# Last layer norm and router inside the second dense pass; the second experts' first bias on DVE, the Gelu after ACT's copies

### Which function is being tuned?

```python
def _layernorm(x, axis=-1, eps=1e-05):
    m = jnp.mean(x, axis=axis, keepdims=True)
    v = jnp.var(x, axis=axis, keepdims=True)
    return (x - m) / jnp.sqrt(v + eps)

def _L1_gnn_ref(X, edge_index, W_root, W_neigh, b):      # n = 3125 rows, 50000 edges
    ...
    H = jax.nn.relu(X @ W_root + neigh_mean @ W_neigh + b)
    diffs = jnp.abs(H[row] - H[col]) ** P                # P = 2
    gg = jax.ops.segment_sum(diffs, row, num_segments=n) / denom
    return jnp.tanh(gg)

def _moe(tokens, router_w, w1, b1, w2, b2):              # 8 experts, top 2, 256 wide
    logits = tokens @ router_w.T
    probs = jax.nn.softmax(logits, axis=-1)
    rw, re = jax.lax.top_k(probs, TOP_K)
    rw = rw / jnp.maximum(rw.sum(-1, keepdims=True), 1e-12)
    combine = jnp.zeros((N, E), tokens.dtype).at[jnp.arange(N)[:, None], re].set(rw)
    out = tokens
    for e in range(E):
        h = jax.nn.gelu(tokens @ w1[e] + b1[e], approximate=False)
        y = h @ w2[e] + b2[e]
        out = out + combine[:, e:e + 1] * y
    return out

x = x + _L0_gnn_ref(_layernorm(x, axis=-1), ...)
x = x + _L0_ffn_ref(_layernorm(x, axis=-1)[None], ...)[0]
x = x + _L1_gnn_ref(_layernorm(x, axis=-1), edge_index, L1_gnn_W_root, L1_gnn_W_neigh, L1_gnn_b)
x = x + _L1_ffn_ref(_layernorm(x, axis=-1)[None], ...)[0]
```

### What was edited?

`NORM_ENDS` splits the 25 tiles into groups (0-4, 5-9, 10-14, 15-19, 20-23, 24). After the last tile of a group DVE takes its statistics, normalises it and adds the normalised rows to x; ACT takes the square root of the group's variances. TensorE turns and routes the ready tiles ("units") at given steps c inside later tiles of the pass, in four PSUM banks and four buffers of hT in turn; the store of the normalised rows is issued between the link loads. Tile 24 alone is turned and routed after the pass. In the second experts the bias product is gone from TensorE: DVE adds the bias from PSUM into `hid`, and ACT applies Gelu in place, after its copies of the turned rows of slot k+1 and of the turned hidden rows of slot k-1. `bias0` moves into a part of hT (left out below, with the lines that only rename it).

```diff
--- before.py
+++ after.py
...
 ONE = 2047
 EQUAL = 32 * 32 * 32
 NPART = 3
+NORM_ENDS = (5, 10, 15, 20, 24, T)
 ADDS_EARLY = 9
 LAG = 2 * GB
...
         rw = sb("rw", [P, 2, 2, X])
         wc = sb("wc", [P, NBASES])
-        bias0 = sb("bias0", [P, D])
         gidx = sb("gidx", [P, KS], I32)
         lists = sb("lists", [P, 2 * KS], I32)
...
         cnt = sb("cnt", [P, 4, T])
         cnt_i = sb("cnt_i", [P, T], I32)
-        hT = sb("hT", [P, 2, 2, P])
+        hT = sb("hT", [P, 4, 2, P])
+        bias0 = hT[:, 2, :, :].rearrange("p k d -> p (k d)")
         gates = sb("gates", [P, TOPK, T])
         tops = sb("tops", [P, 2, T])
...
             sem, "xs_turned xsT_in h_mm act_out hid_out hid_turned hidT_act hidT_dve y_mm y_out".split())
         ys_stored = [sem("ys_stored0"), sem("ys_stored1")]
+        biased = sem("biased")
         back = [sem(f"back{g}") for g in range(CM // TG)]
         combined, root_mm, root_out, pre_out, h_out = map(
...
             q, n, groups = (t - PERM_FROM) * 4 + g, CP // PB, (T - PERM_FROM) * 4
             return q * n // groups, (q + 1) * n // groups
+        def router_units(t):
+            if t < T - 4:
+                return [(t - 6, 3, 10)] if t >= 6 else []
+            if t < T - 1:
+                u = 2 * t - 27
+                return [(u + j, 3 + 10 * j, 10 + 10 * j) for j in range(2) if u + j < NORM_ENDS[3]]
+            return [(NORM_ENDS[3] + j, 16 + j, 21 + j) for j in range(4)]
+        def turned_at(u):
+            return ps[:, (6, 7, 2, 3)[u % 4], 0:D]
         def pairs(eng, body):
...
             sp.dma_start(bias1, a["bias1"].to_broadcast([P, D])).then_inc(wl_in, 16)
             sp.wait_ge(links_added, 16 * C)
+            def store_group(g):
+                t0, t1 = (0, *NORM_ENDS)[g:g + 2]
+                sp.wait_ge(normed, 3 * T + t1)
+                sp.dma_start(hn_tables[1][t0 * P:t1 * P, :].rearrange("(t p) d -> p t d", p=P), hn[:, t0:t1, :]
+                             ).then_inc(hn_stored[1], 16)
             for n in range(2 * T):
                 if n >= 2:
                     sp.wait_ge(links_turned, n - 1)
                 t = n % T
+                if n > T and t - 4 in NORM_ENDS:
+                    store_group(NORM_ENDS.index(t - 4))
                 sp.dma_start(links_f[:, n % 2, :], links[t * A_TILE:(t + 1) * A_TILE, :].rearrange("(p c) o -> p (c o)", p=P)
                              ).then_inc(links_in[n % 2], 16)
+            store_group(NORM_ENDS.index(24))
             sp.wait_ge(dense_mm, 2 * T)
             for k in range(2):
...
                                  a[name][:, k * P:(k + 1) * P, :].rearrange("e c h -> c e h")).then_inc(e1_in, 16)
                 sp.dma_start(e1b[:, k, :], a[f"e1b{k + 1}"].to_broadcast([P, X * D])).then_inc(e1_in, 16)
-            store_table(hn_tables[1], hn, normed, 3 * T, hn_stored[1])
+            store_group(len(NORM_ENDS) - 1)
             load_results(1)
             for t in range(0, T, TG):
...
                 g = l * KM
                 pool.wait_ge(tokens_placed, l + 1)
-                pool.wait_ge(hn_stored[l], 16 * T // TG)
+                pool.wait_ge(hn_stored[l], 16 * (len(NORM_ENDS) if l else T // TG))
                 def tokens_in(k):
...
                 def slot(k, j, last=False):
-                    hold("act", act, h_mm, k + (g + 1))
                     if l == 0:
+                        hold("act", act, h_mm, k + 1)
                         hold("act", act, hid_turned, k)
                         act.activation(hid.rearrange("p (b h) -> p b h", b=2), ps[:, 0:2, 0:HH], ACT.Silu
                                        ).then_inc(act_out, 1)
-                    else:
-                        hold("act", act, hid_turned, k + (g - 1))
-                        act.activation(hid[:, j * D:(j + 1) * D], ps[:, j, 0:D], ACT.Gelu).then_inc(hid_out, 1)
                     if not last:
                         xsT_copy(k + 1, 1 - j)
                     if l == 0:
                         hidT_copy(k, j)
-                    elif not isinstance(k, int) or k:
-                        hidT_copy(k - 1, 1 - j)
+                    else:
+                        if not isinstance(k, int) or k:
+                            hidT_copy(k - 1, 1 - j)
+                        hold("act", act, biased, k + 1)
+                        act.activation(hid[:, j * D:(j + 1) * D], hid[:, j * D:(j + 1) * D], ACT.Gelu).then_inc(hid_out, 1)
                 def hidT_copy(k, j):
...
                 second(2, T - 1, 0)
+            def std_group(g):
+                ts = slice(*(0, *NORM_ENDS)[g:g + 2])
+                act.wait_ge(var_out, 4 + g)
+                act.activation(rstd[:, ts], rstd[:, ts], ACT.Sqrt).then_inc(std_out, 1)
+            def turn_unit(u):
+                act.wait_ge(turned, 3 * T + u + 1)
+                if u >= 4:
+                    act.wait_ge(routed, T + u - 3)
+                act.copy(hT[:, u % 4, :, :].rearrange("p k d -> p (k d)"), turned_at(u)).then_inc(turned_in, 1)
             def tanh_parts():
                 for t in range(T):
+                    if t in NORM_ENDS:
+                        std_group(NORM_ENDS.index(t))
                     if t + 1 < T:
                         turn_links(T + t + 1)
+                    for u, _, _ in router_units(t):
+                        turn_unit(u)
                     act.wait_ge(gg_out, t + 1)
                     act.activation(rest[:, t % 2, :], rest[:, t % 2, :], ACT.Tanh, scale=deg[:, 1, t:t + 1]
                                    ).then_inc(tanh_out, 1)
+                std_group(len(NORM_ENDS) - 1)
+                turn_unit(T - 1)
             std(1)
...
             square_parts()
             tanh_parts()
-            std(4)
-            pairs(act, turn(3, routed, base=T))
             softmax_exp(2)
             experts(1)
...
                           ).then_inc(same_mm, 1)
+            def turn_unit(u):
+                pe.wait_ge(normed, 3 * T + u + 1)
+                if u >= 4:
+                    pe.wait_ge(turned_in, 3 * T + u - 3)
+                for k in range(2):
+                    last = pe.transpose(turned_at(u)[:, k * P:(k + 1) * P], hn_half(u, k), ident)
+                last.then_inc(turned, 1)
+            def route_unit(u):
+                pe.wait_ge(turned_in, 3 * T + u + 1)
+                router_tile(1)(u, u % 4)
             def dense(n):
...
                     if n >= T:
                         pe.wait_ge(third_part, 2 * T + c + 1)
+                        for u, turn_c, use_c in router_units(n - T):
+                            if c == turn_c:
+                                turn_unit(u)
+                            if c == use_c:
+                                route_unit(u)
                     order = range(NPART) if n >= T or c < T - 1 else (1, 2, 0)
                     for i, part in enumerate(order):
...
                     else:
                         for c in range(2):
-                            pe.matmul(ps[:, j, 0:D], xsT[:, j, c, :], e1w1[:, c, bass.ds(e * D, D)],
-                                      start=(c == 0), stop=False)
-                        last = pe.matmul(ps[:, j, 0:D], ones[0:1, :], e1b[0:1, 0, bass.ds(e * D, D)],
-                                         start=False, stop=True)
+                            last = pe.matmul(ps[:, j, 0:D], xsT[:, j, c, :], e1w1[:, c, bass.ds(e * D, D)],
+                                             start=(c == 0), stop=(c == 1))
                     last.then_inc(h_mm, 1)
...
             for n in range(2 * T):
                 dense(n)
-            turned_tiles(3, hn_half, router_tile(1), norm=3)
+            turn_unit(T - 1)
+            route_unit(T - 1)
             count(3, X)
             place_tokens(1)
...
                     dve.wait_ge(tanh_out, t + 1)
                     dve.tensor_tensor(x[:, t, :], x[:, t, :], gg, ALU.add).then_inc(tanh_added, 1)
-                dve.wait_ge(tanh_added, T)
+                    if t + 1 in NORM_ENDS:
+                        last_norm(NORM_ENDS.index(t + 1))
+            def last_norm(g):
+                ts = slice(*(0, *NORM_ENDS)[g:g + 2])
+                dve.wait_ge(tanh_added, ts.stop)
+                for t in range(ts.start, ts.stop):
+                    dve.bn_stats(stats[:, t, :], x[:, t, :]).then_inc(stat_out, 1)
+                dve.wait_ge(stat_out, 3 * T + ts.stop)
+                m, r, st = mean[:, ts], rstd[:, ts], stats[:, ts, :]
+                then(dve.tensor_tensor(m, st[:, :, 1], st[:, :, 4], ALU.add))
+                then(dve.tensor_tensor(r, st[:, :, 1], st[:, :, 4], ALU.subtract))
+                then(dve.tensor_tensor(r, r, r, ALU.mult))
+                then(dve.tensor_scalar(r, r, 0.25, EPS, ALU.mult, ALU.add))
+                then(dve.tensor_tensor(st[:, :, 2], st[:, :, 2], st[:, :, 5], ALU.add))
+                then(dve.scalar_tensor_tensor(r, st[:, :, 2], 1.0 / D, r, ALU.mult, ALU.add))
```

(48 more changed lines are left out.)

### What does the profiler show before the change?

How to read it: one execution, slowest core, us unless ns; L and a number is a source line. 1 busy time by engine, 2 the same in 40 slices (tenths; PEclk the granted TensorE clock), 3 DMA queues, 4 the chain that set the end, 5 groups by cost and what they waited for, 6 DMA issues and landing times.

```text
span 2753.9 us, 32417 instructions
## 1 busy us (share of the span) xinstructions
PE 2154.3 (78%) x9654; PEld 1272.0 (46%) x9655; DVE 964.5 (35%) x2181; ACT 889.9 (32%) x1934; POOL 1389.1 (50%) x1151
## 2 busy tenths in 40 slices
PE   2998698999984676668666754289989999974994
PEld 1544333444434454445444542178834444452662
DVE  6999554444546311111111117112251111135113
ACT  4776366666651111111111112134441121110331
POOL 0487777777776677777877776600000000001662
PEclk9999789898995798888888876699999999965997
DMA  3562677844355322222222224165532223130224
GB/s 119 202 154 92 206 242 271 270 148 136 115 94 151 68 22 19 19 19 20 22 19 19 19 19 96 0 222 208 192 109 107 96 96 108 60 140 20 77 79 164
DMA packets 160056, 291.91 MB, mean 106 GB/s; under 512 B 75269, under 2 KB 112920, under 8 KB 149967
## 3 DMA queue, kind: packets, MB, share of 16 engines
q1 hardware_dynamic: 69199, 208.21, 21.8%
q0 software_dynamic: 90752, 82.34, 16.5%
HBM read 200.26 MB, written 92.08 MB: 106 GB/s over the span
## 4 chain that ended last, share of the span: by engine, by line
PE 46%; POOL 25%; DVE 10%; DMA 8%; issue 8%; ACT 1%; SPq 1%; DVEq 0%; POOLq 0%; ACTq 0%
POOL links L476 18%; PE ps L879 14%; PE ps L877 8%; PE ps L844 5%; DMA arena<-rel_table,gidx 4%; PE ps L858 3%; PE ps L856 3%; PE ps L914 2%; DMA links<-shared,perm_pos 2%; POOL arena L464 2%; DVE arena L1146 2%; POOL results L495 2%; PE ps L800 2%; PE ps L934 2%; POOL hn L489 2%
## 5 line engine op out<-in xcount | busy, mean ns | idle before, releaser
L476 POOL DMA_INDIRECT links<-shared,perm_pos x392 | 621.1, 1584 | 200.0 <-issue 105.4
L489 POOL DMA_INDIRECT hn<-hn_table,tok_rows x112 | 110.1, 983 | 776.3 <-DVEq L1400 731.2
L464 POOL DMA_INDIRECT arena<-rel_table,gidx x416 | 404.1, 971 | 133.9 <-issue 78.2
L879 PE MATMUL ps<-arena 128*128 128x512 bf16 x1875 | 410.2, 378 | 12.9 <-DVE arena L1285 11.5
L614 ACT ACTIVATE ps<-ps,code_of 128x512 f32<-128x512 f32 x400 | 264.7, 662 | 199.4 <-PE ps L858 199.1
L844 PE MATMUL ps<-arena 128*128 128x256 f32 x832 | 279.6, 422 | 56.5 <-DMA arena<-rel_table,gidx 50.7
L930 PE MATMUL ps<-arena,hn 114*128 x560 | 172.0, 467 | 172.6 <-DVE hn L1431 166.7
L909 PE MATMUL ps<-arena,hn 128*128 x896 | 274.5, 459 | 27.5 <-issue 26.6
L879 PEld LDWEIGHTS ps<-arena 128*128 128x128 f16 x1875 | 178.3, 96 | 244.6 <-DVE arena L1285 23.0
L1249 DVE TENSOR_TENSOR hn<-hn,ps 128x256 f32 x416 | 175.3, 421 | 276.3 <-PE ps L844 175.3
L877 PE MATMUL ps<-arena 128*128 128x257 bf16 x1875 | 207.2, 274 | 59.8 <-ACT arena L690 59.8
(11 more groups left out here) (216 smaller groups left out, 2511.6 us busy)
## 6 DMA issues: line engine op xcount, KB each, us to landing
arena<-links SPq DMA_DIRECT2D x50, 1600.0 KB, 6.7
links<-arena SPq DMA_DIRECT2D x25, 1600.0 KB, 6.6
rel_table<-arena SPq DMA_DIRECT2D x25, 1024.0 KB, 4.0
arena<-in_w SPq DMA_DIRECT2D x32, 341.0 KB, 4.4
arena<-results SPq DMA_DIRECT2D x16, 640.0 KB, 8.3
arena<-rel_table,gidx POOLq DMA_INDIRECT x416, 2.9
hn_table<-hn SPq DMA_DIRECT2D x10, 640.0 KB, 4.6
links<-shared,perm_pos POOLq DMA_INDIRECT x392, 3.0
```

Of the source, the lines that this page charges most:

```text
L464: pool.indirect_dma_start(gath[k % (2 * GB)], None, rel_table[:, :], bass.IndirectOffsetOnAxis(ap=gidx[:, k:k + 1], axis=0),).then_inc(gat ...
L476: pool.indirect_dma_start(links[:, :], bass.IndirectOffsetOnAxis(ap=link_i[:, k:k + 1], axis=0), shared[:, k:k + 1], None, compute_op=ALU.add,
L879: last = pe.matmul(ps[:, n % 2, :], lhsT, parts[:, :, part, c, 0:D], start=start, stop=stop)
```

### How fast was the old version?

| what | us |
|---|---|
| timed runs, median (lowest to highest) | 2757.14 (2755.96 to 2757.87) |
| profiled execution, time / span | 2755.68 / 2753.9 |
| second dense pass, one tile | 16.2 |
| ACT's cast of one link tile in that pass | 2.84 |
| 2180 to 2400: TensorE busy / DVE busy / ACT busy, granted clock | 220.00 / 29.23 / 43.61, 1.00 |
| 2455 to 2470: TensorE busy, granted clock | 15.00, 0.50 |
| 2500 to 2535: TensorE busy, granted clock | 13.96, 0.50 |
| 2600 to 2690 (experts): TensorE busy, granted clock | 88.48, 1.00 |
| 2540 to 2690, POOL's 46 scatters: busy, idle before them | 46.2, 51.9 |
| 2540 to 2690, POOL's 46 gathers: busy, idle before them | 44.5, 14.0 |

### Did it help?

The edit saved 2.2% of the run time.

The changed kernel takes 2694.81 us, the median of 4 runs (2693.27 to 2697.70), against 2756.59 us of the kernel before in the same session: a ratio of 0.9776, 95% interval 0.9764 to 0.9788. That is 61.8 us less. The forecast was 2707 us, 50 us less, with a range of 2692 to 2722 us.

What follows compares the result with a forecast made beforehand. TensorE was taken to bound the second dense pass and the experts' loop, with a serial stage between. Terms -36 (serial stage), -7 (add), +27 (pass), -34 (experts) gave -50 us: 2707 us, range 2692 to 2722.

Steps and rivals of the forecast that it cites:

- the serial stage: Between second dense pass and experts: only tile 24 left, about 8.5 of 44.2 us, removing 36 us.
- the add: Adding the normalised rows, 6.75 us on the chain of waits, goes into idle DVE time.
- in the pass: Second dense pass: turning and routing 24 units plus three stalls on ACT's copy cost together about 27 us.
- in the experts: Experts' loop: without bias matmuls the slot falls from 3.25 to 2.62-2.65 us, 34 us over 56 slots.
- 24 units: Turn plus router inside the pass at clock 1.0: 0.6 us each, with switching up to 0.9, 14 to 21 us.
- three stalls of 3 us: Tiles 10, 15, 20: ACT's root before cast and copy makes TensorE wait, 9 us together.
- the add and the later Gelu: Experts' loop: both sit off the path, since the hidden rows are turned a slot later.
- POOL as the next limit: Experts' loop: POOL needs about 1.0 + 0.97 us and two 0.3 us gaps, 2.6 us a slot, just keeping up.
- The strongest way to the other side: Experts: DVE's add, Gelu, turn, copy form a 4.2 us serial round, giving back 53 us: 2794 us; chance of slower 0.02.

Runs made afterwards that it cites:

- experts' part alone: The kernel before with only the second experts' change (DVE adds the bias, no bias product, ACT's copies ahead of Gelu): 2713.02 us, ratio 0.9849.
- norm part alone: The changed kernel with the second experts of the kernel before, so only normalise and router changed: 2736.50 us, ratio 0.9932 against the kernel before.

### Why was the forecast right, and where its terms were off?

**The main cause.** The kernel is 61.8 us faster because two stages got shorter on the path that sets the end. The second experts' part alone took the kernel from 2752.7 to 2713.0 us, ratio 0.985, and the normalise-and-router part alone from 2752.7 to 2736.5 us, ratio 0.993. The two ratios multiply to 0.978, and the whole change has 0.9776. In the traces the span falls by 42.5 us with the first part and by 18.4 us with the second, 60.9 us together, as with the whole change (executions of the kernel before differ by up to 6 us, an agreement this close is partly chance). Of the experts' gain neither half works by itself: it takes the bias product off TensorE and ACT's copies ahead of Gelu, as the steady part below shows.

**The sum.** The forecast's terms were -36 for the serial stage, -7 for the add, +27 in the pass and -34 in the experts, -50 us. The traces have -36.9, -6.8, +24.7 and -40.6 (the loop with its last slot), and 1.3 us less ahead of the second pass, which no part of the change explains: -60.9 us. The term that missed most is that of the experts, 6.6 us too small.

**The serial stage behind the pass: right.** The forecast was that only tile 24 would be left, about 8.5 us of 44.2 (it took 7.4), and that the 6.75 us add of the normalised rows would go from the path: 43 us. The two stretches lost 36.9 and 6.8 us, 43.7.

**What the pass pays: near in sum, in part by luck.** Forecast were 14 to 21 us for 24 units (the turning and routing of one tile each) and three stalls of 3 us, 27 us together; the pass grew by 24.7 us. A unit costs 0.58 us (tiles of 16.78 instead of 16.2), 13.9 us for 24, the low end and 3.6 below the middle of the range. The stalls sum to 10.9 us, 1.9 more than forecast, and so the two misses partly cancel. TensorE waits only 2.3 us for ACT's late copy of the turned rows, but in two of the three tiles the mean granted clock of the next 4 us is then 0.57 (most of them at 0.50), which makes 4.2, 4.2 and 2.5 us: the wait costs 2.5 us, the clock another 1.7. The forecast had no term for the clock. With ACT's square root moved behind the cast and the copy, all three tiles took 16.78 us and the kernel 2683.3 us. The Trainium skill, "TensorE: Matmul & The Clock Gate", section "HAM oscillation — how this bites in real kernels", describes a matmul loop whose waits for transfers let the clock fall, so that the work behind each wait starts slow. Tile 10 agrees (idle 2.27 us, then 0.57), in tile 20 an equal wait was followed by a clock of 1.00. The place isn't fixed either: with the product kept and the copies in front, a kernel with the same pass, tile 15 was the one without a fall, and with Gelu ahead of the copies only tile 15 had one.

**The experts, steady part: size right, reason incomplete.** Forecast was that the dropped product takes 0.63 us off a slot of 3.25. That price is the time from the product to the next instruction of TensorE, in the kernel before:

```profile
2593.01 0.69 PE L916 MATMUL ps<-arena,ones 1*128 x2
...
2593.64 0.44 PE L899 MATMUL ps<-consts,hn 128*128 128x128 f32 x2
```

Behind the first four slots the mean went from 3.245 to 2.625 us, 0.62 less. But the product's removal does not bring it by itself. Four kernels show this, in us a slot behind the first four:

| | Gelu ahead of ACT's copies | copies ahead of Gelu |
|---|---|---|
| bias product on TensorE | 3.245 (before; 3.217 with the new norm part) | 3.217 |
| bias added by DVE | 3.392 | 2.625 (the change) |

Without the product but with Gelu in front, the kernel took 2735.9 us, as if the experts' part had not been made: DVE's add delays Gelu, Gelu delays the copy of the turned rows, and the next hidden product waits for that copy. With the product kept and the copies in front it took 2734.2 us, since TensorE is then full. Only both together free the slot. The forecast had said that the add and the later Gelu are off the path "since the hidden rows are turned a slot later"; the condition that it left out is ACT's order of work, which also keeps the copy of the next slot's rows off that path.

**The experts, first slots: the step that failed.** The forecast applied the full-clock price of the product to all 56 slots, 34 us in all; the loop with its last slot gave 40.6 (38.8 + 1.8), and 4.7 us of the difference lie in the first four slots. TensorE starts the loop at a granted clock of 0.50. The first fence is the kernel before, the second the changed one, TensorE's timeline at the start of the loop.

```profile
2523.96 2.07 PE L914 MATMUL ps<-arena,hn 128*128 x4 [0.76 <-ACT hn L627]
2525.96 1.22 PE L916 MATMUL ps<-arena,ones 1*128 x2
2527.11 0.69 PE L899 MATMUL ps<-consts,hn 128*128 128x128 f32 x2
2528.56 2.07 PE L914 MATMUL ps<-arena,hn 128*128 x4 [0.76 <-ACT hn L627]
```

```profile
2503.70 2.07 PE L970 MATMUL ps<-arena,hn 128*128 x4 [0.85 <-ACT hn L650]
...
2506.95 2.07 PE L970 MATMUL ps<-arena,hn 128*128 x4 [0.76 <-ACT hn L650]
...
2515.59 1.13 PE L970 MATMUL ps<-arena,hn 128*128 x4
```

At that clock the product takes 1.15 us start to start (2525.96 to 2527.11) instead of 0.63, and a slot 4.60 us with it against 3.25 without. The first four slots take 19.1 us before and 11.9 after, 7.2 us instead of the 2.5 that four times 0.63 would give. With the norm part alone they took 20.6 us, with the experts' part alone 12.6: the gain belongs to the slot's form, not to the shorter wait ahead of the loop. Four products at 1.15 us make 4.6 of the 7.2 us. The clock also rises sooner. The mean granted clock is 0.50 up to 2538 us and 0.70 in 2538 to 2542 us before, so it rises about 16 us behind the first hidden product; after, it is 0.50 up to 2510 us and 0.67 in 2510 to 2512 us, about 8 us behind. This goes with the product, not with the order or the norm part: the two other kernels that keep the product on TensorE rise after 21 and 22 us (the norm part alone, and copies in front with the product kept), the four others without it after 6 to 9 us. Why the clock rises later with the product was not isolated.

**POOL as the next limit: nearly.** The forecast had POOL need 2.6 us a slot and just keep up. In the changed kernel TensorE's gap of 0.74 us in each group of four comes first, 2.66 us a slot; with two groups in one round of its loop the mean was 2.56 us, and POOL's issues stood at their shortest, 2.58 us a pair. That POOL is the limit from there on was not tested.

**The strongest way to the other side** was a serial round per slot (DVE's add, Gelu, turn and copy) of 4.2 us and 2794 us. Such a round exists, but at 3.4 us, and only with Gelu ahead of the copies; even then the kernel stays at 2735.9 us, below the time before.

### What carries over to other kernels?

When work moves from a full engine to an idle one, look at the order of work on the engine that comes after it: here 41 us hung on ACT doing its two copies, whose inputs were there before Gelu's, ahead of Gelu. When a helper's work is put inside a stage that keeps TensorE full, put what TensorE will wait for first on each engine; a square root ahead of a copy, three times, cost 10.9 us, part of it by a fallen clock. Price what is taken off the start of a stage at the clock that the start has.

### What did the runs show of the hardware that was not expected?

- A wait of 2.3 us of TensorE in a stretch that is otherwise full was followed by a mean granted clock of 0.57 over 4 us in two of three places (tiles of 20.97, 20.96 and 19.29 us against 16.78); the fall costs 1.7 us beside the 2.5 us of the wait. In a second kernel it followed one of the same three waits.
- In the experts' loop TensorE's clock rose 16 to 22 us behind the first hidden product in the three kernels with the bias product on TensorE, and 6 to 9 us behind it in the five without, though TensorE was busier with the product: 13.6 of 14 us at 0.50 with the norm part alone, 4.6 of 6 us at 0.50 with Gelu ahead of the copies.
- DVE's add starts 0.51 to 0.60 us behind the end of the hidden product in the loop, but 0.31 to 0.33 us behind it in the first four slots, which stand outside the loop. The time is that of DVE's sequencer. In the loop it passes the product's semaphore 0.04 us behind the product; ahead of each add stand the steps that work out the expert's address, and in the loop a second wait whose value is worked out too. In the changed kernel, the sequencer's steps of the add's line (count, shortest/median/longest in ns):

```profile
L1486 DVEq ALU_OP  x112: 45/45/50, 2505.8 to 2650.6; - x112
L1486 DVEq FUSED_REGOPS  x56: 69/69/82, 2506.0 to 2650.7; - x56
```

- ACT's Gelu, with no such address, started 0.20 to 0.27 us behind the bias product's end in the loop of the kernel before (once from 2590.45 to 2590.72).
- POOL left no less than 0.30 us between two indirect transfers that wait for nothing.
